# Fetching a core's own 256 rows by an indirect gather through DRAM, where selection products on TensorE made them

**Trace summary.** One profiled execution on the slowest core, in us unless ns is written; L12 is line 12 of the kernel. 1 busy time (PEld: TensorE's weight loads), 2 busy tenths in 40 slices (PEclk: granted clock), 3 DMA queues, 4 the chain that ended last, 5 costly groups with the idle time before them and its releaser, 6 DMA issues. The chain is left out here.

```text
span 431.1 us, 9118 instructions; the slowest of 8 cores (424.7 to 431.1 us)
## 1 busy us (share of the span) xinstructions
PE 390.5 (91%) x3284; PEld 310.5 (72%) x3284; DVE 300.5 (70%) x670; ACT 223.6 (52%) x468; POOL 204.5 (47%) x242
## 2 busy tenths in 40 slices
PE   4999678987999997999969899979899999999996
PEld 1767566866888786887757778747678877787784
DVE  3798449997677995779744664687667677777633
ACT  2346643528644376453674323365256666665653
POOL 9330333694354543745647764163134554545430
PEclk9799899999899998999969999997799999999999
DMA  7930000000000000000000000041112222222000
GB/s 191 329 97 15 0 2 0 2 2 0 2 2 0 3 0 2 2 2 0 2 2 2 2 1 2 2 144 65 39 37 75 76 73 75 75 76 78 34 4 24
DMA packets 7791, 16.54 MB, mean 38 GB/s; under 512 B 1219, under 2 KB 4164, under 8 KB 7620
## 3 DMA queue, kind: packets, MB, share of 16 engines
q1 hardware_dynamic: 7600, 15.93, 11.9%
q10 hardware_dynamic: 148, 0.04, 0.1%
HBM read 15.70 MB, written 0.26 MB: 37 GB/s over the span
## 5 line engine op out<-in xcount | busy, mean ns | idle before, releaser
L1905 ACT ACTIVATE probs<-psum 128x512 f32<-128x512 f32 (+1 forms) x80 | 44.2, 554 | 39.9 <-PE psum L1769 22.6
L210 DVE TENSOR_REDUCE part_max<-psum 128x1 f32<-128x512 f32 (+1 forms) x80 | 49.0, 632 | 20.2 <-PE psum L197 15.7
L1685 POOL TENSOR_TENSOR ex_lo<-ex_raw,ex_hi 128x768 fp32r<-128x768 f32 x22 | 41.2, 1873 | 44.2 <-ACT ex_hi L1877 44.1
L898 DVE SCALAR_TENSOR_TENSOR conv<-pre,small,conv 128x512 f32<-128x512 f32 x60 | 52.1, 920 | 0.5
L554 POOL TENSOR_TENSOR scan<-scan,decay 128x512 f32<-128x512 f32 x16 | 27.4, 1714 | 42.7 <-DVE scan L983 42.7
L104 PE MATMUL psum<-stage 128*128 128x512 f32 (+1 forms) x80 | 34.0, 425 | 3.0 <-DVE stage L880 2.4
L745 ACT ACTIVATE scan<-psum 128x512 f32<-128x512 f32 x32 | 19.1, 598 | 31.9 <-PE psum L1303 31.7
L105 PE MATMUL psum<-stage 128*128 128x512 f32 (+1 forms) x80 | 31.8, 398 | 0.0
L106 PE MATMUL psum<-stage 128*128 128x512 f32 (+1 forms) x80 | 31.8, 398 | 0.0
L1379 PE MATMUL psum<-wo,y_gated 128*128 128x256 f32 x128 | 31.5, 391 | 0.0
L1702 POOL TENSOR_TENSOR h_lo<-gated,h_hi 128x256 fp32r<-128x256 f32 x22 | 16.2, 737 | 32.1 <-ACT h_hi L1953 32.0
(11 more groups left out here) (286 smaller groups left out, 1155.6 us busy)
## 6 DMA issues: line engine op xcount, KB each, us to landing
ex_raw<-in_experts SPq DMA_DIRECT2D x22, 384.0 KB, 3.2
scan<-in_factors SPq DMA_DIRECT2D x1, 2048.0 KB, 16.3
x<-in_u SPq DMA_DIRECT2D x3, 512.0 KB, 17.8
xc<-in_w_xbc SPq DMA_DIRECT2D x1, 640.0 KB, 9.0
zs<-in_w_zdt SPq DMA_DIRECT2D x1, 520.0 KB, 6.9
x<-in_u SPq DMA_DIRECT2D x2, 256.0 KB, 3.9
wo<-in_w_out SPq DMA_DIRECT2D x1, 512.0 KB, 19.6
k_parts<-in_w_own SPq DMA_DIRECT2D x1, 274.0 KB, 6.0
```

The source lines that it names most:

```text
L210: nc.vector.tensor_reduce(s.part_max[:, p % 2, sp % SPH, first // BANK:first // BANK + 1], s.psum[:, MAX_BANKS[u], 0:w], AX, ALU.max).then ...
L898: nc.vector.scalar_tensor_tensor(conv[:, n, :], pre[:, n, w:w + BLK], conv_w[:, n, w:w + 1], conv[:, n, :], ALU.mult, ALU.add).then_inc(co ...
L1685: nc.gpsimd.tensor_tensor(w_lo[:, e % WRING, :], w_raw[:, e % RAWS, :], w_hi[:, e % WRING, :].bitcast(F32), ALU.subtract).then_inc(w_lo_re ...
L1905: nc.scalar.activation(probs[:, n % PRING, 0:w], psum[:, B_S + n % 2, 0:w], ACT.Exp, scale=float(DH) ** -0.5).then_inc(prob_ready, 1)
```

**Starting point.**

| what | value |
|---|---|
| time, median of 3 runs | 431.77 us (429.62 to 432.83) |
| profiled execution: its own time, its span on the slowest core | 432.8 us, 431.1 us |
| spans of the eight cores | 424.7 to 431.1 us |
| PE busy | 390.5 us (91%) |
| DVE, ACT, POOL busy | 300.5, 223.6, 204.5 us |
| moved by DMA | 16.54 MB, mean 38 GB/s |

**Computes.**

```python
x = L0_attn_u                                   # (1, 2048, 256) f32
xn = _layernorm(x)
x = x + mamba2(xn, ...) + factor_mix(xn, ...)   # layer 0, a scan over all 2048 tokens
xn = _layernorm(x)
x = x + attention(xn, Wq, Wk, Wv, Wo) + moe(xn, router, experts, shared)   # layer 1
```

**Patch.** The selection products, the 0/1 matrix `pick` and the two copies to `x_own` are gone. SP stores each group of four finished tiles to a DRAM scratch, one scratch for each half of the tokens, and GpSimd issues two indirect DMAs, each of which reads 128 rows of 1 KB from a scratch by an index table. The first stands in GpSimd's list near the end of the first phase, the second in the second phase, ahead of the splitting of the expert weights. DVE waits for both before it adds the first expert's output.

```diff
+def own_gather(nc, pool, s, half):
+    pool.wait_ge(s.index_in, 16)
+    pool.wait_ge(s.rows_out[half], 16 * NB // OT)
+    nc.gpsimd.indirect_dma_start(s.x_own[:, half, :], None, s.x_rows[half], bass.IndirectOffsetOnAxis(s.own_index[:, half:half + 1], 0)).then_inc(s.own_in, 16)
...
-OWN_ROWS = {(NC - 1, 1): [0, 1, 2, 3], (NC - 1, 2): [4, 5, 6], (NC - 1, 3): [7], (NC, 1): [8, 9], (NC, 2): [10], (NC, 3): [11, 12],
-            (NC + 1, 1): [13], (NC + 1, 3): [14], (NC + 2, 1): [15]}
-OWN_BANKS = (B_SEG, B_ST)
...
         (first phase, sync)
-            sp.dma_start(s.pick[:], a["pick"]).then_inc(pick_in, 16)
+            sp.dma_start(s.own_index[:], a["own_index"]).then_inc(s.index_in, 16)
...
+            for half in range(OT):
+                rows = s.x_rows[half].rearrange("(t p) d -> p t d", p=P)
+                for b in range(half * NB // OT, (half + 1) * NB // OT):
+                    tiles = slice(b * CH, (b + 1) * CH)
+                    sp.wait_ge(x_done, (b + 1) * CH)
+                    sp.dma_start(rows[:, b * CH % (KEYS // P):b * CH % (KEYS // P) + CH, :], x[:, tiles, :]).then_inc(s.rows_out[half], 16)
...
         (first phase, gpsimd)
             y_scale(NC - 1)
             second_scale(NC - 2)
+            pool.wait_ge(ring_mm, SLOT["tr", NB - 1, HALVES - 1] + 1)
+            own_gather(nc, pool, s, 0)
             key_rotated(NB - 2)
             second_scale(NC - 1)
...
         (first phase, vector)
-                if c in (NC, NC + 2):
-                    half = (c - NC) // 2
-                    dve.wait_ge(own_mm, half + 1)
-                    nc.vector.tensor_copy(s.x_own[:, half, :], psum[:, OWN_BANKS[half], 0:D]).then_inc(own_out, 1)
...
         (first phase, tensor)
-            def own_rows(tiles):
-                for t in tiles:
-                    half, j = divmod(t, KEYS // P)
-                    pe.wait_ge(x_done, t + 1)
-                    ...
-                    i = nc.tensor.matmul(psum[:, OWN_BANKS[half], 0:D], s.pick[:, PICK_AT - j * OQ:PICK_AT - j * OQ + P], x[:, t, :],
-                                         start=j == 0, stop=j == KEYS // P - 1)
...
-                own_rows(OWN_ROWS.get((c, 1), []))
...
-                own_rows(OWN_ROWS.get((c, 2), []))
...
-                own_rows(OWN_ROWS.get((c, 3), []))
...
         (second phase, gpsimd)
             nc.gpsimd.tensor_tensor(q_rot[:, :, DH // 2:DH], q_parts[2][:], q_parts[3][:], ALU.add).then_inc(pool_rope, 1)
+            own_gather(nc, pool, s, 1)
             for e in range(NE + 3):
...
         (second phase, vector)
                     if e == 0:
                         dve.wait_ge(comb_ready, 1)
+                        dve.wait_ge(s.own_in, 16 * OT)
```

More of the change, by code:

```diff
@@ L87 @@
 OW = P // GQ
-PICK_AT = P - OQ
 SPH = SPANS // OT
@@ L403, in mixer_phase @@
             "xbc_in", "zdt_in", "wo_in", "pw_in", "fac_in", "small_in", "rope_in", "phase2_in"))
-        x_first, bias_raw_in, values_set, pick_in = [sem("x_in_0a"), x_in[0]], sem("bias_raw_in"), sem("values_set"), sem("pick_in")
+        x_first, bias_raw_in, values_set = [sem("x_in_0a"), x_in[0]], sem("bias_raw_in"), sem("values_set")
         masks_set, zeroed, a_exp, a_ready, wo_scaled, fac_mm = (sem(n) for n in (
@@ L426, in mixer_phase @@
             "seg_ready", "xw_ready", "state_dec", "zs_ready", "off_ready", "sums_ready", "yvar_ready", "yr_ready", "rstd2_ready", "rope_step", "rope_done"))
-        pow2_step, own_mm, own_out = sem("pow2_step"), sem("own_mm"), sem("own_out")
+        pow2_step = sem("pow2_step")
         line_step, own_at_in, left_zero = sem("line_step"), sem("own_at_in"), sem("left_zero")
@@ L1380, in projected @@
                 i.then_inc(out_mm, 1)
-            def own_rows(tiles):
-                for t in tiles:
-                    half, j = divmod(t, KEYS // P)
-                    pe.wait_ge(x_done, t + 1)
[L1387 to L1390, removed]
-                    i = nc.tensor.matmul(psum[:, OWN_BANKS[half], 0:D], s.pick[:, PICK_AT - j * OQ:PICK_AT - j * OQ + P], x[:, t, :],
-                                         start=j == 0, stop=j == KEYS // P - 1)
-                    if j == KEYS // P - 1:
-                        i.then_inc(own_mm, 1)
             def maxima_ahead(chunks):
@@ L2109, in program @@
         s.ident, s.ident_b = sb("ident", [P, P]), sb("ident_b", [P, P], BF16)
-        s.pick = sb("pick", [P, 2 * P - OQ])
+        s.own_index = sb("own_index", [P, OT], mybir.dt.int32)
+        s.x_rows = [nc.dram_tensor(f"x_rows_{half}", (KEYS, D), F32, kind="Internal").ap() for half in range(OT)]
+        s.index_in, s.own_in, s.rows_out = sem("index_in"), sem("own_in"), [sem(f"rows_out_{half}") for half in range(OT)]
         s.mask_q, s.mask_k = sb("mask_q", [P, SPAN], BF16), sb("mask_k", [P, 2, SQ], BF16)
@@ L2185, in constants @@
         arrays["own_" + name] = np.ascontiguousarray(table[tokens].reshape(OT, P, half).transpose(1, 0, 2))
-    own = np.arange(P)[:, None] == tokens[:OQ][None, :]
     arrays["own_at"] = np.array([[tokens[0]]], np.int32)
-    arrays["pick"] = np.pad(own.astype(np.float32), ((0, 0), (PICK_AT, P - OQ)))
+    arrays["own_index"] = np.ascontiguousarray((tokens % KEYS).reshape(OT, P).T).astype(np.int32)
     hidden = np.where(np.arange(SPAN)[None, :] > tokens[:SQ][:, None], np.float32(NEG), np.float32(0.0)).astype(np.float32)
```

**Predicted.** TensorE was taken to bound the first phase's last steps. Removing its products would save 4 us before the last residual (6 less 2 of waits) and 1 us behind, 5 us in all: 426.8 us, range 422.5 to 431.0.

**After the run.** New time over old: 0.9873, so faster.

| | kernel before | changed kernel |
|---|---|---|
| time, median of the runs beside each other | 432.79 us (n = 5) | 426.67 us (n = 5) |
| ratio | | 0.9873, 95% interval 0.9845 to 0.9901 |
| profiled execution: its own time, span of its slowest core | 432.8 us, 431.1 us | 426.67 us, 424.9 us |
| spans of the eight cores | 424.7 to 431.1 us | 419.7 to 424.9 us |
| start of the second phase, mean of the cores | 280.8 us | 276.4 us |

In single runs cores of one die show a lower granted clock than the others (0.81 to 0.86 in the changed kernel's run of 462.96 us), and every ratio and mean of spans leaves such runs out.

The account below looks back on a forecast made before the run.

Parts of the forecast that it names:

- TensorE is the bound of the last steps: End of first phase, 257 to 272 us: TensorE busy 14.75 of 15 us, 8.5 us of it selection products, all removed.
- not all of it is time: End of first phase: after the last residual, 10.5 us are a latency chain in which only some products stand in the way.
- 4 us ahead of the last tile's residual and 1 us behind it, 5 us in all: End of first phase: three quarters of products, 6 us, precede the residual; less 2 us of waits, 4 us; 1 us behind.
- the ring of two PSUM banks: Ahead of the last residual: TensorE would wait for banks emptied by ACT and DVE, giving back 2 us.
- The stores and gathers lie off the path: Both phases: stores use idle DMA engines; first gather's issue disappears in GpSimd's 2.50 us wait; second's rows are needed later.
- The rest of the kernel runs as before: After the first phase: everything should start 5 us earlier and otherwise run unchanged.
- when the second gather's rows are needed: Second phase: issued at its start, rows needed only by the first expert's addition, tens of microseconds later.
- The strongest way to the other side: Gather issues hold GpSimd 4 us or more, delaying norm and weight splitting; about 432 us; no separate chance given.
- the prediction's estimate of 1 to 2 us: GpSimd before the last tile's variance: estimated time to issue a gather, with no profile row behind it.

**Why the prediction was right, and where it was not.**

**The main cause.** The kernel is 6.1 us faster in the medians (432.79 to 426.67 us, ratio 0.9873), first of all because its first phase ends 4.4 us earlier: TensorE, the bound of that phase's last steps, no longer runs 16 selection products. With only those put back into the changed kernel the second phase starts at 280.9 us again (before 280.8, changed 276.4), and the time is 429.59 us. A second cause is a side effect: the second gather's issue, 1.1 us on GpSimd, holds its first splitting of expert weights back until VectorE has rotated the queries. Before, a subtraction of that rotation waited behind the splitting and took 1.79 us for 0.29 us; this collision is gone. That makes the second phase 0.8 to 1.6 us shorter on a core at equal clock. The kernel before, with nothing but a wait that does the same, took 429.35 us against 432.81 us. The two gains don't add in the time: with the products gone and the collision left in, by a second gather moved behind the splitting, the kernel took 426.53 us, no more than the changed kernel.

**TensorE is the bound of the last steps, and all of its 8.5 us for the products go, but not all of it is time.** Right. Put back, the products fill TensorE from 257 to 272 us to 14.75 of 15 us again, and 8.5 us of work are worth 4.4 us of the phase's end, 4.8 us of the steps behind the last tile's gating.

**4 us ahead of the last tile's residual and 1 us behind it, 5 us in all.** Right, in the mechanism and nearly in size: 3.8 and 0.9 us, the same on all eight cores. With only the 11 products ahead of the residual put back, the 3.8 us were all lost again and the 0.9 us behind it were kept. The 2 us that the prediction gave back for the ring of two PSUM banks came true too: 11 of 16 products are 5.8 of the 8.5 us, and 3.8 were gained. TensorE was busy for 13.23 of the 15 us, and in them the profile puts 1.7 us of its waits down to ACT and VectorE, which empty that ring, where it was 0.2 us before.

**The stores and gathers lie off the path.** Right where the runs can tell. The first gather's issue took 1.50 us and shortened GpSimd's wait ahead of the last variance from 2.50 to 0.39 us. With all stores and gathers left out (the fetched rows are then missing from the result) the second phase started at 276.3 us, with them at 276.4 us, and took the same time at equal clock within 0.3 us. A cost of up to 0.7 us in the time (425.99 against 426.67 us) isn't excluded.

**The rest of the kernel runs as before.** This step failed. The second phase did not run as before: at full clock it takes 143.6 to 143.9 us on a core, where it took 144.8 to 144.9 us. The prediction asked only when the second gather's rows are needed, and not what an added 1.1 us on GpSimd does to the operations that follow it. It moved a splitting of 1.96 us out of the way of a subtraction on VectorE, which fell from 1.79 to 0.29 us. The row that would have told it is that subtraction's: 1.79 us for 128x128 elements, beside 0.28 us for the product of the same shape ahead of it.

**The number.** 426.8 us was predicted and 426.67 us measured, and that close a hit is luck. The prediction took 5 us from 431.77 us, the median of three runs; beside the changed kernel the median was 432.79 us. The gain was 6.1 us, 1.1 more than predicted, and the low start hid it. Nor do the parts add in the time: the products alone are worth 2.9 us there (429.59 to 426.67 us) with the collision gone and 6.1 us (432.67 to 426.53 us) with it left in on seven of eight cores, the wait alone 3.5 us. In the mean of all cores' spans they add better. It fell by 5.0 us, from 427.3 to 422.3 us; with the products put back it was 426.3 us, with the collision left in 422.6 us. So the products are worth 4.0 to 4.7 us of it. The end of the collision is worth 1.0 to 1.7 us while the products run (1.7 for the wait alone, 427.9 to 426.2 us) and 0.3 us without them, which is within the spread of the runs.

What the time adds is the granted clock of the slowest of eight cores. A core of the changed kernel whose clock was 0.85 from 10 to 45 us into the second phase took 147.4 to 147.6 us for it, one at full clock 143.6 us; five of the eight had the former, and with all products back none had less than 0.90. So a part of the products' gain is lost again with the clock on the slowest core; what decides how long a core stays at the lower level is open. Open too is how much of the time the end of the collision gives in the changed kernel itself.

**The strongest way to the other side** was a gather whose issue holds GpSimd for 4 us or more. It held it for 1.50 and 1.09 us, as the prediction's estimate of 1 to 2 us had it.

**What to carry to other kernels.**

Work taken from the engine that bounds a stage is worth what is left after the waits that it filled: here 4.4 of 8.5 us, estimated well by splitting it at the last tile's residual, behind which a product cost 0.19 us of the end and ahead of which 0.35 us. An operation whose duration is several times that of its neighbours of the same shape is a row to explain before any change near it; here one wait of GpSimd gave 3.5 us, where the rebuild of the data path gave 6.1 us. And where the time is that of the slowest of eight cores, compare the start of a stage and its length at equal clock on all cores: they separate effects of 1 us that the time does not. Steps between two named instructions are sharper still: here they agreed on eight cores to 0.04 us.

**What the hardware showed that was not expected.**

- A VectorE subtraction with both inputs in SBUF, 128x128 f32, took 0.29 us alone and 1.79 to 1.89 us when it began inside a GpSimd subtraction of 1.96 us; it ended 0.15 us after that. When it began 0.09 us ahead of GpSimd's, it took 0.29 us and GpSimd's took 1.90 us. GpSimd's takes 1.83 us without overlap. VectorE's product of the same shape took 0.54 us when it began inside a GpSimd addition of 0.86 us, and ended 0.15 us after that; the next one, which began together with the splitting, took 0.28 us.
- An indirect gather of 128 rows of 1 KB held GpSimd for 1.0 to 1.5 us and, on the slowest core of the changed kernel, landed 3.0 to 3.2 us after its issue. A store of 512 KB from SBUF to DRAM landed there after 3.3 to 3.6 us.
- At the same kernel and the same stage the granted clock differed from core to core, from 1.00 to 0.83 over 35 us, and a core's second phase with it: in the kernel before by 2.6 us at 0.90 (144.8 to 147.4 us) and 4.5 us at 0.83, in the changed kernel by 3.9 us at 0.85 (143.6 to 147.5 us).
